# Loads of the x rows of three tiles issued at other places in one DMA queue's order

**Profile.** How to read it: one execution, slowest core, us unless ns; L and a number is a source line. 1 busy time by engine, 2 the same in 40 slices (tenths; PEclk the granted TensorE clock), 3 DMA queues, 4 the chain that set the end, 5 groups by cost and what they waited for, 6 DMA issues and landing times.

```text
span 376.0 us, 4374 instructions
## 1 busy us (share of the span) xinstructions
PE 362.9 (97%) x1612; PEld 300.5 (80%) x1612; DVE 251.0 (67%) x472; ACT 119.2 (32%) x188; POOL 12.5 (3%) x25
## 2 busy tenths in 40 slices
PE   8799999799999999999999999999999999999993
PEld 8668888588888887888888888888888888888882
DVE  0788798989988987967398527534555454445564
ACT  4564363232233213323633422222122212221210
POOL 1100010000000001100000000000000000000000
PEclk9899999999999999999999999999999999999998
DMA  8999999999999956200001001301111011111112
GB/s 249 309 213 305 235 255 257 274 205 247 331 249 206 185 194 228 102 14 0 28 8 50 1 2 56 112 2 56 56 58 55 12 46 56 56 58 56 56 32 82
DMA packets 73269, 46.95 MB, mean 125 GB/s; under 512 B 60320, under 2 KB 64416, under 8 KB 71456
## 3 DMA queue, kind: packets, MB, share of 16 engines
q1 hardware_dynamic: 73248, 46.67, 47.7%
HBM read 42.47 MB, written 4.19 MB: 124 GB/s over the span
## 4 chain that ended last, share of the span: by engine, by line
PE 77%; SPq 13%; DMA 5%; DVE 3%; issue 1%
PE bank L1045 15%; PE bank L1044 15%; PE bank L1043 15%; PE bank L987 10%; PE bank L984 10%; PE bank L981 10%; SPq L271 10%; DMA strip<-in_adj 4%; SPq L284 2%; DMA AT<-in_adj 1%; DVE strip L611 1%; DVE SL L678 1%; SPq L294 1%; SPq L275 1%; DVE ZL L684 0%
## 5 line engine op out<-in xcount | busy, mean ns | idle before, releaser
L1043 PE MATMUL bank<-UH,ATH 128*128 128x512 f32 x256 | 99.6, 389 | 0.0
L1044 PE MATMUL bank<-UL,ATH 128*128 128x512 f32 x256 | 99.6, 389 | 0.0
L1045 PE MATMUL bank<-UH,ATL 128*128 128x512 f32 x256 | 99.6, 389 | 0.0
L981 PE MATMUL bank<-ZH,SH 128*128 128x512 f32 x248 | 96.7, 390 | 1.5 <-ACT ZH L439 1.5
L984 PE MATMUL bank<-ZL,SH 128*128 128x512 f32 x248 | 96.7, 390 | 1.4 <-DVE ZL L684 1.4
L987 PE MATMUL bank<-ZH,SL 128*128 128x512 f32 x248 | 96.6, 389 | 0.3 <-DVE SL L678 0.3
L710 DVE TENSOR_TENSOR ATL<-AT,ATH 128x1024 fp32r<-128x1024 f32 (+2 forms) x48 | 40.3, 867 | 77.1 <-ACT ATH L467 77.1
L467 ACT ACTIVATE ATH<-AT 128x1024 fp32r<-128x1024 f32 (+2 forms) x48 | 37.1, 803 | 89.6 <-PE bank L1045 83.8
L432 ACT ACTIVATE SH<-strip 128x1024 fp32r<-128x1024 f32 (+2 forms) x48 | 37.5, 812 | 62.6 <-PE bank L987 57.3
L1044 PEld LDWEIGHTS bank<-UL,ATH 128*128 128x128 f32 x256 | 48.0, 188 | 10.1
L1043 PEld LDWEIGHTS bank<-UH,ATH 128*128 128x128 f32 x256 | 48.0, 188 | 10.1
(11 more groups left out here) (53 smaller groups left out, 163.0 us busy)
## 6 DMA issues: line engine op xcount, KB each, us to landing
AT<-in_adj SPq DMA_DIRECT2D x112, 128.0 KB, 4.0
strip<-in_adj SPq DMA_DIRECT2D x14, 1024.0 KB, 6.8
XZ<-in_x SPq DMA_DIRECT2D x18, 256.0 KB, 5.9
xr<-in_x SPq DMA_DIRECT2D x16, 256.0 KB, 2.7
out<-outr SPq DMA_DIRECT2D x16, 256.0 KB, 2.0
strip<-in_adj SPq DMA_DIRECT2D x3, 512.0 KB, 6.2
col<-in_adj SPq DMA_DIRECT2D x4, 256.0 KB, 3.7
col<-in_adj SPq DMA_DIRECT2D x1, 1024.0 KB, 9.1
```

The source lines that it names most:

```text
L981: nc.tensor.matmul(banks[b][:, :], wh, ZH[zs][:, :], start=first, stop=False)
L1043: nc.tensor.matmul(bank[:, :], wh, UH[:, k, :], start=opens and n == 0, stop=False)
L1044: nc.tensor.matmul(bank[:, :], wh, UL[:, k, :], start=False, stop=False)
L1045: last = nc.tensor.matmul(bank[:, :], wl, UH[:, k, :], start=False, stop=ends)
```

**Old kernel.**

| What | Value |
|---|---|
| median of 3 runs | 378.08 us (377.26 to 379.03) |
| the profiled execution, time and span | 377.8 us, 376.0 us |
| TensorE matmul busy | 362.9 us (97%) |
| VectorE busy | 251.0 us (67%) |
| ScalarE busy | 119.2 us (32%) |
| HBM read, written | 42.47 MB, 4.19 MB |
| issue to landing, median: strip, x rows, a piece of a block | 6.8, 5.9, 4.0 us |

**Computes.**

```python
# x: 2048 x 512, adj: 2048 x 2048, both float32
A = (adj + adj.T) * 0.5
A = A + eye(2048)
dinv = sum(A, axis=1) ** -0.5               # 0 where the sum is not positive
M = dinv[:, None] * A * dinv[None, :]
y = (1e-08 * ones((N, N)) @ M) @ x          # as it is written for a constant Coefficient2
# here Coefficient2 and A are both adj:
y = (adj @ M) @ x
out = layernorm(x + y, axis=-1, eps=1e-05)
```

**Patch.** The x rows of tiles 5, 6 and 7 are 256 KB each. Those of tile 5 were issued behind strip 6 and now go ahead of the column block of tiles 6 and 7; those of tile 6 were issued behind strip 7 and now go ahead of strip 6; those of tile 7 were issued behind the first half of the column block of tiles 8 and 9 and now go right behind strip 7. Nothing else differs.

```diff
             load_strip(4)
             load_strip(5)
             load_x(4)
+            load_x(5)
             load_block(6, 1)
             load_block(6, 0)
+            load_x(6)
             load_strip(6)
-            load_x(5)
             load_strip(7)
-            load_x(6)
+            load_x(7)
             load_block(8, 1)
-            load_x(7)
             load_block(10, 0)
```

**Forecast.** The prediction took TensorE to bound the kernel, busy 362.9 of 376.0 us. It added 0 for ZH and 0.6 to 1.4 us for strip 6, about 1.1, to 378.08: 379.2 us, range 377.4 to 381.4.

**After the run.** Slower: a run takes 0.51% more time than it did.

The changed kernel takes 380.68 us (median of 15 runs, 378.62 to 384.72); the kernel before takes 378.41 us (15 runs, 375.70 to 381.03). The ratio is 1.0051, with a 95% interval of 1.0027 to 1.0076: slower, by about 2.3 us; the interval leaves open on which side of half a per cent the true change lies.

The account below looks back on a forecast made before the run.

Parts of the forecast that it names:

- The early x rows buy nothing: Step 9: ZH of tile 5 comes early, TensorE does one matmul sooner, then waits for ZL as before; 0 gained.
- Two loads ahead of strip 6 cost 0.6 to 1.4 us: SyncE's queue: two x loads ahead delay strip 6 by an estimated 1.4 us, less idle queue found; plus 0.6 to 1.4.
- Strip 6 is what sets the end: Step 9's gap ends with ZL of tile 5, behind tile 6's row sum on VectorE, which strip 6 releases at 67.36.
- Strip 6 sooner could not help much: VectorE, step 9: the two turns end 0.22 us ahead of the row sum, capping the gain at about 0.2 us.
- Later waits give nothing back: After step 9: later x loads wait for TensorE, so later gaps move along with the delay and don't take it back.
- the sum ended with the delay: Whole kernel: 0 for ZH plus 0.6 to 1.4 us for strip 6, about plus 1.1 us, giving 379.2 us.
- The stall of the queue that was named as the way to a larger loss: SyncE's queue stalls again, as for 4.64 us at 49.83; half or all carried, about 381.5 us; slower had chance 0.28.

**Why the prediction was right in its direction and short by half.**

The main cause of the slowdown is a longer gap of TensorE at step 9 and the lower clock behind it. The row sum of tile 6 waits for its strip, strip 6, which the moved loads make later; the low part ZL of tile 5 stands behind that sum on VectorE; and TensorE waits for ZL. In the profiled executions the first matmul on ZL started at 73.21 us, against 70.38 before, and the matmuls behind the gap ran at a granted clock of 0.50, against 1.00 before. With the loads left where the change put them and ZL of tile 5 taken ahead of the turns and the row sum, the kernel took 377.31 us, against 380.68 with the change and with the kernel before 378.41 (beside the change) and 378.79 (beside this run): TensorE had no wait at step 9, and the loss was gone.

- *The early x rows buy nothing.* The prediction said that ZH would be ready sooner and that TensorE would do one matmul and wait for ZL as before. This held: ZH started at 63.91 instead of 68.06, one matmul ran at 68.12, and the next waited 4.70 us for ZL.
- *Two loads ahead of strip 6 cost 0.6 to 1.4 us.* As the price of the loads this held, and it varied more than one trace tells. From the issue of the x rows of tile 4 to that of strip 6 it took 16.43 us before; in three executions with all loads moved (one with nothing else changed, one with ZL moved too, one with the gap filled) it took 18.26, 17.04 and 17.40 us, so 1.83, 0.61 and 0.97 us more. The two loads' own issues were 1.36, 1.29 and 1.23 us of that; the rest is the block's 16 issues between them. In the profiled execution of the change the queue was also 1.04 us late before any moved load, and ZL came 2.4 us later against TensorE's own progress, past the upper bound.
- *Strip 6 is what sets the end.* This held with a part left out: in the profiled execution of the change VectorE first waited 1.99 us for the column block, which the load of tile 5 also precedes, and then 0.56 us for strip 6.
- *Strip 6 sooner could not help much.* In an execution with the load of tile 5 moved alone nothing on VectorE waited for strip 6, and TensorE still stood for 1.96 us at step 9. The order of VectorE's work alone holds a gap there.
- *Later waits give nothing back.* A later wait of TensorE, at 147 us before, was 0.33 us before and 0.51 us after. The third load, to which the prediction gave no price, is neutral: with the load of tile 7 moved alone the ratio was 0.9996 (0.9968 to 1.0024).
- *The step that failed: the sum ended with the delay.* It came to plus 1.1 us, or 379.2 us; measured were plus 2.3 us and 380.68 us. The missing term is TensorE's clock behind the wider gap. In the profiled execution it stood at 0.50 from 73.21 to 79.12 us, and 13 matmuls started 0.43 us apart instead of 0.23, which cost about 2.75 us with the two ends. Over all runs the mean granted clock was 0.9863 with the change and 0.9909 before, an estimated 1.7 us at most of the 2.3. With 14 matmuls on zero weights put into the gap, the clock stayed at 1.00 behind it and the kernel took 379.39 us, 1.3 us less than the change. Both point to the missing term as the larger part of the loss; the intervals of the two times overlap, so its size is not settled.
- *The stall of the queue that was named as the way to a larger loss* was not what came: the block's 16 issues took 16.39 us after and 15.91 before, 0.48 us more and not 2 to 4. That 380.68 us lies in the stated range of 377.4 to 381.4 is therefore in part luck: the way to the slower side that it priced was this stall, and the clock was in no term.

The Trainium skill, "TensorE: Matmul & The Clock Gate", section "Part 1: The HAM clock gate", lists two states of the clock gate, 2.4 GHz and half of it, and gives 426.7 ns from start to start for a matmul of 512 columns at the lower one and 215.7 ns at the upper. The trace agrees on the first, 0.43 us apart at a granted clock of 0.50, and is a little above the second, at 0.23 us.

What stays open is how the 2.3 us divide between the loads of tiles 5 and 6. Moved alone they gave 1.0049 (1.0018 to 1.0080) and 1.0023 (0.9996 to 1.0050), and neither of their two profiled executions showed the delay: with tile 5 alone nothing waited for strip 6, and with tile 6 alone the row sum started 0.18 us sooner than before. The mean granted clocks, 0.9887 and 0.9908 against 0.9909 before, point to the load of tile 5 for the clock's part, but each kernel has one trace only. Open too is why, in the profiled execution of the change, the queue was 1.04 us late before the first moved load.

**What to carry to other kernels.**

A wait that a change removes is worth something only if the engine that sets the time is not held by another wait at the same place; here ZH came 4.15 us sooner and ZL, behind another engine's order and another load, ended the gap. A load moved up in a shared queue can make the transfers behind it later (here the two loads' own issues took 1.23 to 1.36 us), so first ask which of them ends last, and if a low part stands behind a slow load, move the low part (here 377.31 us, against 380.68 with the low part where it was). When an idle stretch of TensorE grows, the estimate needs a second term for matmuls that may follow it at the lower clock (about 2.75 us in one execution here, an estimated 1.7 us at most on average).

**What the runs showed of the hardware that was not expected.**

A gap that is broken by a matmul can lower TensorE's clock too: with the load of tile 6 moved alone, idle times of 1.75 and 0.99 us with one matmul between them were followed by ten matmuls at a mean of 0.55 of the clock, and with the load of tile 5 alone 1.52 and 0.97 us at 41 to 43 us by 3.61 us at 0.53, while 1.07 and 0.99 us in the kernel before, and one unbroken gap of 1.96 us at step 9 with the load of tile 5 alone, were followed by a clock of 1.00.

The same two loads of 256 KB, put into the same queue, held the next transfer's issue back by 1.83, 0.61 and 0.97 us in three executions, though the two loads' own issues took 1.36, 1.29 and 1.23 us: what varied was the time of the 16 issues between them, 16.43, 15.28 and 15.70 us, against 15.96 before. So one trace is not enough to price a load. Nor does a later issue always mean a later arrival: with the load of tile 6 moved alone strip 6 was issued 0.78 us later than before and let the row sum start 0.18 us sooner.
